# A shared feed-forward moved from the expert pairs to the gap between two phases of a decoder kernel

### Which function is being tuned?

```python
def _mlp(x, gw, uw, dw):
    return jax.nn.silu(x @ gw.T) * (x @ uw.T) @ dw.T
rw = _route(x, gate_w, gate_bias)             # weights of the 8 chosen experts of each token
expert_out = jax.vmap(lambda gw_, uw_, dw_: _mlp(x, gw_, uw_, dw_))(Wg, Wu, Wd)
routed = jnp.einsum('eth,te->th', expert_out, rw)
shared = _mlp(x, Sg, Su, Sd)
out = (routed + shared).reshape(B, S, H)
...
x = x + _L1_ffn_ref(_layernorm(x, axis=-1), ...)
```

### Which lines change?

The shared feed-forward of all 32 groups of two sequences now runs between the two phases. A group has gate and up of both halves in two banks of PSUM (`SGU`, two sets), one SiLU over 512 columns, one product, and two groups later the down product in a bank of its own (`SY`, two). Its buffers for `own_t` and `res` grow from two to four. TensorE does six steps of it ahead of the ranks of the last batch and the rest after the last tick; the pairs wait for `s_summed` of all groups. VectorE does a step after every four steps of the routing of the last batch, one with each column of the table, and then the rest. The expert weights are loaded in four parts between the loads of groups 4 to 8, and the table is loaded behind the loads of the last group. Three small tiles (`upperb`, `gate_b`, `dest0`) change their place in memory.

```diff
+        SH, R_S = 2, 4
+        NSH = NSEQ // SH
...
-        SH, SH_EVERY = 2, NP // (NSEQ // 2)
-        SH_GU, SH_ACT, SH_MUL, SH_DOWN, SH_SUM = (0, 3), (1, 4), (2, 5), 6, 8
+        W_PARTS = 4
+        SH_BEFORE = 4
...
-        SHARED = wide[:, 0, :]
+        SGU = (wide[:, 0:2, :], wide[:, 2:4, :])
+        SY = (small[:, 2, :], small[:, 3, :])
...
+            for i in range(4):
+                filled(sp, res_out, NSEQ - 4 + i)
+                filled(sp, lnt_out, NSEQ - 4 + i)
...
+            for g in range(NSH):
+                load_shared(g)
+                part = g - R_S
+                if 0 <= part < W_PARTS:
+                    a, b = part * (E // W_PARTS), (part + 1) * (E // W_PARTS)
+                    sp.dma_start(w_gu[:, a * 2 * I:b * 2 * I], wgu_d[:, a * 2 * I:b * 2 * I]).then_inc(w_in, 16)
+                    sp.dma_start(w_down[:, a * P:b * P], wdown_d[:, a * P:b * P]).then_inc(w_in, 16)
             sp.wait_ge(tables, 1)
             sp.dma_start(tab_d.rearrange("(c p) -> p c", p=P), expert_of[:, :], allow_slow_non_contiguous=True
                          ).then_inc(table_in, 16)
...
-            sp.dma_start(w_gu[:, :], wgu_d).then_inc(w_in, 16)
-            sp.dma_start(w_down[:, :], wdown_d).then_inc(w_in, 16)
...
-                if t % SH_EVERY == SH_EVERY - 1:
-                    load_shared(t // SH_EVERY + 1)
...
+            def shared(k):
+                if k < NSH:
+                    pe.wait_ge(own_in[k % R_S], 32 * (k // R_S + 1))
+                    if k >= 2:
+                        pe.wait_ge(s_made, k - 1)
+                    for c in range(2):
+                        for j in range(2):
+                            a = w_at["shared_gu"][0] + (2 * j + c) * I
+                            mm = pe.matmul(SGU[k % 2][0:I, c, j * SH * P:(j + 1) * SH * P], w[:, a:a + I],
+                                           own_t[:, k % R_S, :, :].rearrange("p q n -> p (q n)"), start=True, stop=True)
+                    mm.then_inc(sgu_mm, 1)
+                g = k - 2
+                if 0 <= g < NSH:
+                    pe.wait_ge(s_made, g + 1)
+                    if g >= 2:
+                        pe.wait_ge(s_summed, g - 1)
+                    for q in range(SH):
+                        for c in range(2):
+                            mm = pe.matmul(SY[g % 2][:, q * P:(q + 1) * P], s_hid[:, g % 2, c, q * P:(q + 1) * P],
+                                           s_down[:, c * P:(c + 1) * P], start=c == 0, stop=c == 1)
+                    mm.then_inc(sy_mm, 1)
...
+                if n == NSEQ + 11:
+                    for k in range(SH_BEFORE + 2):
+                        shared(k)
                 if (n - 15) % GR == 0:
                     ranks((n - 15) // GR, 1, ("r_e", n - 10))
...
+            for k in range(SH_BEFORE + 2, NSH + 2):
+                shared(k)
+            pe.wait_ge(s_summed, NSH)
             pe.wait_ge(table_in, 32)
...
-                if t < NP:
-                    g, r = t // SH_EVERY, t % SH_EVERY
-                    if r in SH_GU:
-                        shared_gu(g, SH_GU.index(r))
-                    if r == SH_DOWN:
-                        shared_down(g)
...
+            for g in range(NSH):
+                act.wait_ge(sgu_mm, g + 1)
+                if g >= 2:
+                    act.wait_ge(s_made, g - 1)
+                nc.scalar.activation(s_act[:, g % 2, :, :], SGU[g % 2][0:I, :, 0:SH * P], ACT.Silu).then_inc(s_acted, 1)
             act.wait_ge(table_in, 32)
...
+            def along(steps):
+                nonlocal at
+                for _ in range(steps):
+                    route(NSEQ - 1)
+                shared(at)
+                at += 1
+
+            while at < SH_BEFORE:
+                along(4)
+            choose(NB - 1)
+            ranks_out(NB - 1, 1)
+            while state[NB - 1] != "end":
+                along(4)
...
+                along(0)
...
+            while at < NSH + 2:
+                along(0)
+            dve.wait_ge(s_summed, NSH)
             dve.wait_ge(table_in, 32)
```

More of the change, by code:

```diff
@@ L110, in build @@
         identb = sa("identb", [P, P], BF16)
-        upperb = sa("upperb", [P, P], BF16)
         causal4 = sa("causal4", [P, 4, P], BF16)
@@ L121, in build @@
         sign_w = sa("sign_w", [P, P])
-        gate_b = sa("gate_b", [P, E])
         eps = sa("eps", [P, 1])
@@ L132, in build @@
         own_rows = sa("own_rows", [P, C4])
-        dest0 = sa("dest0", [P, 1])
         def three(name, i=None):
@@ L197, in build @@
         rows = sa("rows", [P, 4, GR, ROW])
+        upperb = sa("upperb", [P, P], BF16)
+        gate_b = sa("gate_b", [P, E])
+        dest0 = sa("dest0", [P, 1])
         sc = sa("sc", [P, 3, GR, E])
@@ L236, in build @@
         table = sb("table", [1, 2 * TCOLS * P], I32)
+        SH, R_S = 2, 4
+        NSH = NSEQ // SH
+        own_t = sb("own_t", [P, R_S, SH, P])
+        res = sb("res", [P, R_S, SH, P])
+        s_act = sb("s_act", [I, 2, 2, SH * P])
+        s_hid = sb("s_hid", [I, 2, 2, SH * P])
+        acc = sb("acc", [P, NSEQ, P])
         NP, R_T, R_Y, R_D, R_H = NT // 2, 8, 4, 8, 3
@@ L245, in build @@
         y = sb("y", [P, R_Y, 2, P])
[L246 to L250, removed]
         R_G = 4
@@ L298, in build @@
         y_sent = [sem(f"y_sent{u}") for u in range(R_Y)]
-        own_in = [sem(f"own_in{u}") for u in range(2)]
+        own_in = [sem(f"own_in{u}") for u in range(R_S)]
         sgu_mm, s_acted, s_made, sy_mm, s_summed = (sem(n) for n in ("sgu_mm", "s_acted", "s_made", "sy_mm", "s_summed"))
@@ L402, in _, with load_shared @@
                     clear(3 * PER_B // PER_CLEAR + n * (PER_B // PER_CLEAR // GR) + i)
+            done(sp, "r_e", NSEQ - 1)
+            done(sp, "r_g", NSEQ - 1)
+            done(sp, "r_no", NSEQ - 1)
+            done(sp, "h_rs", NSEQ - 1)
+            for i in range(4):
+                filled(sp, res_out, NSEQ - 4 + i)
+                filled(sp, lnt_out, NSEQ - 4 + i)
+            def load_shared(g):
+                if g >= R_S:
+                    sp.wait_ge(s_summed, g - R_S + 1)
+                sp.dma_start(own_t[:, g % R_S, :, :], lnt_d[g * SH:(g + 1) * SH].rearrange("s f n -> f s n")).then_inc(own_in[g % R_S], 16)
+                sp.dma_start(res[:, g % R_S, :, :], res_d[g * SH:(g + 1) * SH].rearrange("s n f -> n s f")).then_inc(own_in[g % R_S], 16)
+            for g in range(NSH):
[5 more added lines that the diff above has]
+                    sp.dma_start(w_down[:, a * P:b * P], wdown_d[:, a * P:b * P]).then_inc(w_in, 16)
             sp.wait_ge(tables, 1)
@@ L413, in _ @@
                 sp.wait_ge(sent[i], 16 * TOPK * GR * (NB // 4))
[L414 to L423, removed]
             def load_got(s):
@@ L433, in store_sum @@
                 sp.dma_start(out_d[s], acc[:, s, :]).then_inc(stored, 16)
-            load_shared(0)
             for t in range(NP):
@@ L757, in _ @@
                 weighted("b", "c_ve", n - 3, 3, ("d_ve", n - 6))
-                free_of_ranks((n - 15) // GR)
+                if live(n - 4):
+                    free_of_ranks((n - 15) // GR)
                 turn("g", n - 4, 1, ("r_e", n - 10))
@@ L790, in _ @@
                 ctx_keys_values("c", 0, n, 0, ("c_te", n))
+            for k in range(SH_BEFORE + 2, NSH + 2):
+                shared(k)
+            pe.wait_ge(s_summed, NSH)
             pe.wait_ge(table_in, 32)
[L792 to L813, removed]
+            pe.wait_ge(w_in, 32 * W_PARTS)
             experts = {}
@@ L1097, in _ @@
                     nc.scalar.activation(act_g[:, j % 2, :, :], gate, ACT.Silu).then_inc(g_act, 1)
[L1098 to L1101, removed]
         @block.gpsimd
@@ L1618, in route, with shared @@
                     state[s // GR] = next(routers[s // GR], "end") or state[s // GR]
+            def shared(k):
+                if k < NSH:
+                    dve.wait_ge(s_acted, k + 1)
+                    if k >= 2:
+                        dve.wait_ge(sy_mm, k - 1)
+                    nc.vector.tensor_tensor(s_hid[:, k % 2, :, :], s_act[:, k % 2, :, :], SGU[k % 2][0:I, :, SH * P:2 * SH * P],
+                                            ALU.mult).then_inc(s_made, 1)
+                g = k - 2
+                if 0 <= g < NSH:
+                    dve.wait_ge(sy_mm, g + 1)
+                    dve.wait_ge(own_in[g % R_S], 32 * (g // R_S + 1))
+                    nc.vector.tensor_tensor(acc[:, g * SH:(g + 1) * SH, :].rearrange("p q n -> p (q n)"),
+                                            res[:, g % R_S, :, :].rearrange("p q n -> p (q n)"), SY[g % 2][:, 0:SH * P], ALU.add
+                                            ).then_inc(s_summed, 1)
             def choose(b):
@@ L1634, in ranks_out @@
                 state[b] = "after"
-            for n in range(TICKS):
+            for n in range(NSEQ + 11):
                 if (n - 15) % GR == 0:
@@ L1690, in _ @@
                 route(n - 13)
+            at = 0
```

(3 more changed lines are left out.)

### What does the profiler show before the change?

One profiled execution on the slowest core, in us unless ns is written; L12 is line 12 of the kernel. 1 busy time (PEld: TensorE's weight loads), 2 busy tenths in 40 slices (PEclk: granted clock), 3 DMA queues, 4 the chain that ended last, 5 costly groups with the idle time before them and its releaser, 6 DMA issues.

```text
span 2888.6 us, 105491 instructions
## 1 busy us (share of the span) xinstructions
PE 2486.0 (86%) x39618; PEld 2042.7 (71%) x39618; DVE 1655.2 (57%) x4865; ACT 1415.6 (49%) x4418; POOL 1828.1 (63%) x2203
## 2 busy tenths in 40 slices
PE   4789999999999999999999999976058888888883
PEld 3567778777777777777777777765046777777773
DVE  2345566766666667666667676654323455555555
ACT  0345555555555555555555555542034455445442
POOL 2233434666666666666666666665757777777775
PEclk9999999999999999999999999985579999999896
DMA  8211121223232323232323221112755677777774
GB/s 247 60 51 54 39 57 39 88 74 95 74 96 74 95 74 95 74 96 73 96 74 95 74 81 46 49 54 72 196 190 171 195 232 223 223 223 226 227 235 137
DMA packets 345940, 337.40 MB, mean 117 GB/s; under 512 B 106679, under 2 KB 311055, under 8 KB 345104
## 3 DMA queue, kind: packets, MB, share of 16 engines
q1 hardware_dynamic: 302440, 225.72, 27.3%
q0 software_dynamic: 43008, 104.93, 10.5%
HBM read 137.58 MB, written 192.94 MB: 114 GB/s over the span
## 4 chain that ended last, share of the span: by engine, by line
PE 65%; POOL 9%; issue 9%; DMA 8%; ACT 6%; DVE 3%; DVEq 1%; SPq 0%; ACTq 0%; POOLq 0%
PE wide L588 8%; DMA ys_d<-y,dest 7%; PE small L636 7%; PE wide L581 6%; PE small L641 6%; POOL ys_d L1231 5%; PE wide L565 4%; PE wide L575 4%; PE wide L569 4%; POOL xs_d L1196 3%; PE small L505 2%; PE small L651 2%; ACT pt_h L944 2%; PE small L495 2%; ACT pt_a L944 2%
## 5 line engine op out<-in xcount | busy, mean ns | idle before, releaser
L1231 POOL DMA_INDIRECT ys_d<-y,dest x576 | 558.1, 969 | 191.0 <-issue 144.2
L1196 POOL DMA_INDIRECT xs_d<-rows,idx x512 | 530.2, 1035 | 116.0 <-issue 116.0
L1349 DVE TENSOR_REDUCE mx_b<-wide 128x8 f32<-128x960 f32 x128 | 148.2, 1158 | 190.6 <-PE wide L581 190.5
L1349 DVE TENSOR_REDUCE mx_h<-wide 128x8 f32<-128x960 f32 x128 | 148.2, 1158 | 156.7 <-PE wide L581 156.7
L944 ACT ACTIVATE pt_h<-wide 120x1024 f32<-120x1024 f32 x128 | 132.1, 1032 | 213.8 <-PE wide L588 213.8
L1730 DVE CAST dest<-tok 128x1 int32 x576 | 77.5, 152 | 278.1 <-DMA ys_d<-y,dest 179.5
L1349 DVE TENSOR_REDUCE mx_a<-wide 128x8 f32<-128x1024 f32 x128 | 156.7, 1224 | 106.9 <-PE wide L581 106.0
L944 ACT ACTIVATE pt_a<-wide 128x1024 f32<-128x1024 f32 x128 | 131.1, 1025 | 129.1 <-PE wide L588 129.0
L944 ACT ACTIVATE pt_b<-wide 120x1024 f32<-120x1024 f32 x128 | 131.4, 1027 | 107.6 <-PE wide L588 89.6
L831 PE MATMUL small<-consts,hid 128*88 128x128 f32 x576 | 118.8, 290 | 61.3 <-ACT hid_t L1084 38.4
L1142 POOL TENSOR_SCALAR ln_b<-x_b,mv,rstd 128x128 f32<-128x128 f32 x64 | 54.9, 858 | 168.8 <-ACT rstd L884 168.8
(11 more groups left out here) (348 smaller groups left out, 7994.5 us busy)
## 6 DMA issues: line engine op xcount, KB each, us to landing
tok<-xs_d SPq DMA_DIRECT2D x288, 256.0 KB
xs_d<-zeros SPq DMA_DIRECT2D x72, 768.0 KB
got<-ys_d SPq DMA_DIRECT2D x64, 512.0 KB, 5.1
xs_d<-nowhere SPq DMA_DIRECT2D x72, 256.0 KB
ys_d<-y,dest POOLq DMA_INDIRECT x576
xs_d<-rows,idx POOLq DMA_INDIRECT x512
w_gu<-wgu_d SPq DMA_DIRECT2D x1, 5632.0 KB
x_in<-x_d SPq DMA_DIRECT2D x64, 64.0 KB, 1.8
```

Of the source, the lines that this page charges most:

```text
L1196: nc.gpsimd.indirect_dma_start(out=xs_d, out_offset=bass.IndirectOffsetOnAxis(ap=idx[:, b % 2, q, j:j + 1], axis=0), in_=rows[:, b % 4, q, ...
L1231: nc.gpsimd.indirect_dma_start(out=y_rows, out_offset=bass.IndirectOffsetOnAxis(ap=dest[:, t % R_D, i, :], axis=0), in_=y[:, t % R_Y, i, : ...
L1349: nc.vector.tensor_reduce(mx[k][:, s % 2, 2 * half:2 * half + 2, :], wide[:, 2 * half:2 * half + 2, :].rearrange("p c (i n) -> p c i n", i ...
```

### How long did it take before?

| | before |
|---|---|
| time, median of 3 runs | 2895.94 us |
| profiled execution, its own time | 2890.41 us |
| span of the profiled execution | 2888.6 us |
| TensorE (PE) busy | 2486.0 us, 86% |
| VectorE (DVE) busy | 1655.2 us, 57% |
| ScalarE (ACT) busy | 1415.6 us, 49% |
| GpSimd (POOL) busy | 1828.1 us, 63% |
| mean granted TensorE clock | 0.937 |
| DMA | 337.40 MB, mean 117 GB/s |

### Did it help?

Change in run time: +2.0%.

The changed kernel takes 2953.84 us, median of eight runs (2949.73 to 2958.80), against 2896.93 us of the kernel before (2891.53 to 2898.43). The ratio is 1.0199, 95% interval 1.0188 to 1.0210: 57 us slower. Some 5 us of the difference lie ahead of the shared stage: TensorE's last gate matmul of the first phase begins at 2017.1 us before and at 2022.3 us after.

What follows compares the result with a forecast made beforehand. The prediction took GpSimd to set the end both between the phases and in the expert phase. First pair 30 us later, less 20 us won back, gave +10 us: 2906 us, between 2866 and 2940.

Steps and rivals of the forecast that it cites:

- The direction: Whole kernel: slower by 10 us, to 2906 us, with chances of 0.52 for slower and 0.34 for faster.
- the length of the shared stage: Between the phases: 32 groups take 125 us from 2022 us, end near 2147 us; first pair near 2150 us.
- ten groups at the slower pace: Start of the shared work between the phases: 10 slow groups take 52 us, the 22 quick ones 73 us.
- may hold up some groups: Between the phases: 8.5 MB of expert weights go between the shared loads and may delay groups; no time given.
- The gain in the expert phase: Expert phase without shared work: at most 47 us of GpSimd's idle time that was not issue, 20 us expected back.
- The lower clock as the reason for a small gain: Expert phase: a less loaded TensorE may get a lower clock, so 20 us of the possible 47 us come back.
- The last sends should keep their place: Between the phases: GpSimd's last sends of routed rows, the last landing at about 2116 us, should not move.

### Why the prediction named the right side and too small a size

**The direction: right, but for another reason than the one given.** The forecast was 2906 us, slower: TensorE's 125 us of shared work between the phases would outlast GpSimd's last sends of token rows and push the first pair of experts back by 30 us, more than the 20 us that the pairs would win. The kernel became 57 us slower (2896.93 to 2953.84 us). In the two traces GpSimd's first scatter of `y`, the first result of the pairs, moved from 2130.5 to 2201.0 us, which is all of the difference of these two executions (70 us, where the medians differ by 57), so the place was named rightly. But the work itself pushes nothing back. With 28 of the 32 groups' loads left out and TensorE's empty loop ticks dropped, all of the shared arithmetic stayed between the phases, the first scatter came at 2129.7 us, and the kernel took 2890.8 us, no more than before the change (2895.45 us in that comparison). That the forecast still named the slower side was in part luck.

**Main cause.** The shared stage before the first pair takes 159 us, because its 32 groups are fed through a ring of four buffers (`own_t` and `res`) whose loads are issued only when the sum of the fourth group before is done. With loads for only the first four groups the kernel took 2906.4 us, 47 us less; with seven buffers and the same bytes it took 2914.9 us, 39 us less, and the stage 121 us. In both of these runs the weights were also issued earlier, since each part of them follows a load in SyncE's order; how much of the gain is theirs was not measured apart. A group costs 2.62 us when no load is waited for and 3.4 us in the smooth part of the ring of four. While the expert weights went through the same queue, TensorE did three groups in 38 us (2046 to 2084 us), and 14 us of that were the pause told below.

**The step that failed most: the length of the shared stage.** The forecast added TensorE's work (107 us at the better clock, 125 us with ten groups at the slower pace) and started the pairs at 2150 us. That work was priced too high: 32 groups at 2.62 us are 84 us, and the whole stage took 98 us when neither loads nor empty ticks held it up. What lacked a price were the loads: those of `own_t` and `res` it put at nothing, and of the weights it said only that they "may hold up some groups". The stage took 159 us, and the pairs began at 2193 us in place of the forecast 2150 us. Before the change each group had nine pairs of experts, about 23 us, for its load; after it one group follows another in about 3 us, and even twice the buffers (four in place of two) no longer hide it: the sum that frees a buffer comes two steps behind its group's first matmuls, so TensorE has one step of 2.87 us to do while the sum, the issue and the landing take 3.9 us.

**A second cost that was not seen: TensorE's empty ticks.** The shared groups are put in two places of TensorE's program, six before the ranks of the last batch and the rest behind the last tick. Between them lie seven ticks of its loop that have only waits, met long before. (The change ends VectorE's loop ahead of its empty ticks, but not TensorE's.) In the kernel before, TensorE went through these while it had nothing else to do. With loads for four groups alone, taking these ticks out brought the time from 2906.4 to 2890.8 us, 15.6 us. In the changed kernel itself the pause is 14.2 us long, of which 8.5 us lie behind the landing of the load that the next group needs; dropping the ticks there alone was not tried.

**The gain in the expert phase: wrong, 20 us forecast and none measured.** The forecast took 47 us of GpSimd's idle time between scatters, those that the profile does not label "issue", as what a less loaded TensorE could give back. One wait of it, 15.7 us, was the pause before the first scatter, and the rest were gaps of 0.30 us between scatters, the same length as those labelled "issue". From the first to the last scatter it is 732.4 us before and 732.3 us after. With the shared work left out of the kernel before, that took 2893.7 us against 2895.5 us, ratio 0.9996 (0.9986 to 1.0005). The work was free where it was.

**The lower clock as the reason for a small gain: not the reason.** In a window of 200 us of the expert phase the granted clock, a mean of its two levels of 1.2 and 2.4 GHz, was 0.91 before and 0.87 after, and GpSimd was busy 152 us in both; the clock did not set the end there.

**"The last sends should keep their place": wrong, without effect.** These are GpSimd's last sends of token rows to the experts, which need the routing of the last batch. TensorE did its part of that routing, the ranks, behind six shared steps that waited for loads: at 2064.6 us in place of 2029.1 us. VectorE waited 19.3 us for them and GpSimd 8.2 us in turn, and the last send started at 2128.5 us in place of 2113.8 us. The shared stage ended 58 us later still, so no time hung on it. With seven buffers the last send started at 2115.5 us.

**The table: not in the sum.** The table of experts, which every pair reads, is loaded behind the last group now, and the pairs begin 7 us after the last sum. Moving it to the middle of the groups took 2955.6 us, no less than the changed kernel, since a load behind it then took 11.0 us. What it costs at the end stays open.

**How it adds up.** From the changed kernel, deeper buffers take off 39 us, leaving out the remaining loads a further 8.5 us, and dropping the empty ticks 15.6 us, to 2890.8 us, 4.6 us under that run's own kernel before (2895.45 us). That last run does all of the shared arithmetic between the phases, so TensorE's work itself fits beneath GpSimd's sends. The order of the steps matters: the 15.6 us were measured only with the loads left out. The forecast gave the weights 8.5 MB; the profile lists four parts of 2,112 KB, 8.65 MB.

### What carries over to other kernels?

Look at the waits of the engine that bounds a phase one by one: many gaps as long as its own issue gap are no idle time, whatever engine they are put down to, and work taken off another engine then gives nothing back. When work is moved to where it runs back to back, price its loads anew: the depth of a ring that hid a load behind nine pairs need not hide it behind two groups. And when work is put behind a loop's drained ticks, read what the engine still has to walk through before it gets there.

### What did the runs show of the hardware?

- Waits that are met already are not free in numbers: without seven ticks of 44 such waits each TensorE's idle time between the ranks and the next group fell from 16.46 to 2.73 us, an estimate of 45 ns for one (13.73 us over 308).
- A transfer of 5 KB in pieces of 4 bytes (the table's way out) took 9.9 us in the changed kernel's chain. With the table moved to the middle of the groups, a load of 128 KB issued 2.5 us after it took 11.0 us.
- In the run with seven buffers, four of SyncE's issues of loads stood for 5 to 11 us while parts of the weights were in the queue, where most take 0.4 to 0.5 us:

```profile
2048.44 8.06 SPq L424 DMA_DIRECT2D res<-res_d  x1
2059.76 10.83 SPq L423 DMA_DIRECT2D own_t<-ln_d  x1
```
